# Channel-first copies of x and the context loaded from memory in place of TensorE transposes

**Profiler page.** One profiled execution on the slowest core, in us unless ns is written; L12 is line 12 of the kernel. 1 busy time (PEld: TensorE's weight loads), 2 busy tenths in 40 slices (PEclk: granted clock), 3 DMA queues, 4 the chain that ended last, 5 costly groups with the idle time before them and its releaser, 6 DMA issues.

```text
span 1555.6 us, 35564 instructions
## 1 busy us (share of the span) xinstructions
PE 1452.7 (93%) x11942; PEld 1243.8 (80%) x11943; DVE 838.2 (54%) x2128; ACT 719.3 (46%) x1200; POOL 613.7 (39%) x883
## 2 busy tenths in 40 slices
PE   2899999999999999689999999999999997999995
PEld 1677777777777787578888888888888886888885
DVE  3355655555555656254544544444445444777777
ACT  1455555566655545224444444444444442444443
POOL 0346656666666545411222222222222222444444
PEclk9799999999999999799999999999999999999998
DMA  5223333333333321131122221221221213555553
GB/s 151 62 96 110 116 110 116 122 113 113 115 117 110 103 76 59 66 122 53 59 68 60 62 68 54 68 65 56 68 64 58 68 57 133 171 170 170 170 170 116
DMA packets 110164, 151.65 MB, mean 97 GB/s; under 512 B 12908, under 2 KB 78066, under 8 KB 110066
## 3 DMA queue, kind: packets, MB, share of 16 engines
q1 hardware_dynamic: 88306, 106.19, 23.0%
q0 software_dynamic: 13056, 35.80, 6.3%
q10 hardware_dynamic: 8704, 8.39, 1.5%
HBM read 85.15 MB, written 65.18 MB: 97 GB/s over the span
## 4 chain that ended last, share of the span: by engine, by line
PE 57%; POOL 22%; issue 16%; DVE 2%; DMA 1%; ACT 1%; SPq 1%; POOLq 0%; DVEq 0%
PE ps L1104 35%; PE ps L1168 12%; POOL expert_rows L476 7%; PE ps L1122 5%; POOL wall L466 3%; POOL nrm L448 3%; POOL area L484 2%; POOL area L492 2%; PE ps L1155 2%; POOL nrm L452 1%; POOL nrm L450 1%; POOL nrm L445 1%; PE ps L997 1%; PE ps L1002 0%; DMA area<-in_wunits 0%
## 5 line engine op out<-in xcount | busy, mean ns | idle before, releaser
L1104 PE MATMUL ps<-area,wall 128*128 128x256 f16 x4992 | 579.5, 274 | 10.5 <-DVE area L869 6.9
L1104 PEld LDWEIGHTS ps<-area,wall 128*128 (+1 forms) x4992 | 486.7, 98 | 70.3 <-issue 11.2
L1168 PE MATMUL ps<-wall,area 128*128 x1728 | 200.5, 273 | 4.0 <-issue 2.8
L914 DVE SCALAR_TENSOR_TENSOR area<-area,ps 128x1024 f32<-128x1024 f32 x72 | 87.9, 1221 | 202.5 <-ACT area L644 202.4
L1168 PEld LDWEIGHTS ps<-wall,area 128*128 128x128 f16 x1728 | 167.6, 98 | 28.0 <-issue 8.9
L502 POOL TENSOR_TENSOR dest<-second,area 128x2 uint32<-128x2 uint32 x72 | 13.9, 194 | 407.1 <-ACT area L640 366.2
L507 POOL DMA_INDIRECT expert_out<-area,dest x144 | 140.0, 972 | 82.9 <-POOL dest L502 52.2
L636 ACT CAST area<-area 128x1024 f16<-128x1024 f32 x72 | 75.3, 1046 | 174.4 <-DVE area L908 174.4
L476 POOL DMA_INDIRECT expert_rows<-area,posr x128 | 126.3, 986 | 36.4 <-issue 35.6
L644 ACT ACTIVATE area<-ps 128x1024 f32<-128x1024 f32 x72 | 73.7, 1024 | 143.6 <-PE ps L1104 143.6
L911 DVE TENSOR_TENSOR area<-area 128x1024 f16<-128x1024 f32 x72 | 88.2, 1226 | 81.3 <-ACT area L636 81.3
(11 more groups left out here) (170 smaller groups left out, 2497.0 us busy)
## 6 DMA issues: line engine op xcount, KB each, us to landing
area<-expert_rows SPq DMA_DIRECT2D x72, 258.0 KB, 2.7
area<-expert_out SPq DMA_DIRECT2D x64, 256.0 KB, 4.0
area<-in_wunits SPq DMA_DIRECT2D x54, 256.0 KB, 2.8
area<-in_x SPq DMA_DIRECT2D x32, 256.0 KB, 2.8
area<-in_ctxt SPq DMA_DIRECT2D x32, 256.0 KB, 2.7
x_rows<-area SPq DMA_DIRECT2D x32, 256.0 KB, 2.1
x_cols<-area SPq DMA_DIRECT2D x32, 256.0 KB
area<-x_cols SPq DMA_DIRECT2D x32, 256.0 KB, 2.7
```

The lines of the kernel that those rows point to most:

```text
L914: v.scalar_tensor_tensor(out=tthg, in0=tthg, scalar=1.0, in1=g_ps, op0=ALU.add, op1=ALU.mult).then_inc(thg_s, 1)
L1104: last = mm(acc_ps[:, hch * TR:(hch + 1) * TR], wunit(e, w * DC + ch, pw, hch * P, (hch + 1) * P), xT[:, at:at + TR], start=ch == 0 and k ...
L1168: last = mm(ty_ps[:, h, :], thT[c.slot(2)][:, pa, at:at + P], wdown(ec, hch, pw), start=hch == 0 and k == 0, stop=hch == HC - 1 and k == 2)
```

**Old kernel.**

| what | value |
|---|---|
| median of 3 runs | 1554.69 us (1554.39 to 1555.62) |
| the profiled execution: time, span | 1557.44 us, 1555.6 us |
| TensorE busy over the span | 1452.7 us (93%) |
| TensorE, ScalarE, GpSimd busy in 300 to 400 us | 96.29, 58.06, 61.07 us |
| DMA rate in 300 to 400 us | 109 GB/s |
| TensorE's granted clock, 100 to 600 us | 1.00 of full speed |
| TensorE busy in 600 to 640 us | 34.72 of 40 us |
| the fp32 transposes (L971) | 384 in all, from 23.5 to 618.4 us |
| padding stores issued from | 24.01 us, the first weights at 29.07 us |
| DMA rate in 20 to 25, 25 to 30, 30 to 35 us | 4, 294, 228 GB/s |

**Computes.**

```python
# attn: with x (64,128,256)
Bu_proj = (x @ B_w.T) @ C_w.T
h = exclusive_scan(sigmoid(log_decay), Bu_proj)
x = layernorm(x + sigmoid(x @ gate_w.T + gate_b) * h)
# xattn: ctx (64,128,256), d = 256
Sim = (x @ w1)[:, :, None] + (ctx @ w2)[:, None, :] + einsum('bid,bjd->bij', x * w3, ctx) + b_sim
hq = softmax(Sim, 2) @ ctx
hc = softmax(max(Sim, 2), 1) weighted sum of x
x = layernorm(x + concat([x, hq, x * hq, x * hc]) @ W_qv + b_qv)
# ffn: top 2 of 8 experts by x @ router_w.T + bias, and a shared expert
x = layernorm(x + moe(x) + shared(x))
```

**Patch.** The host also lays x and the context out channel-first, in the order in which the transposes left them, and passes them as two more inputs. SyncE loads them into rings of three buffers, beside the row-first loads that remain. The x and context transposes, their ScalarE copies and their semaphores go; the readers wait for the loads instead, and waits that had held only through the removed work are written out.

```diff
@@ -70,7 +70,7 @@
     return ap.rearrange("p (s n) -> p s n", s=2)
 
 
-def build(nc, x, ctxt, Bw, CwT, gwT, gate_b, log_decay, w_sim, b_sim, W_qv, b_qv, rwT, ebias, wunits,
+def build(nc, x, ctxt, xT, cT, Bw, CwT, gwT, gate_b, log_decay, w_sim, b_sim, W_qv, b_qv, rwT, ebias, wunits,
           c_ident, c_tri, c_iota8, c_iotap, c_jrow, c_ereg, c_third, out, xs, ys, x2d, x2Td):
     with ExitStack() as stack:
         def sb(name, shape, dt=F32):
@@ -88,8 +88,8 @@
             return ps[:, i * 512:(i + n) * 512]
 
 
-        xT_ps, x1T_ps = bank(0), bank(0)
-        cT_ps, x2T_ps = bank(1), bank(1).bitcast(F16)
+        x1T_ps = bank(0)
+        x2T_ps = bank(1).bitcast(F16)
         gate_ps = bank(2).rearrange("p (s n) -> p s n", s=2)
         pc_ps, hc_ps = bank(2)[:, 0:2], bank(2)[:, 8:12]
         bp_ps = bank(3).rearrange("p (s n) -> p s n", s=2)
@@ -186,8 +186,8 @@
         a = Arena(area, 0, AREA)
         x_sb = a.ring(3, W2)
         c_sb = a.ring(4, W2)
-        xT_sb = a.take(W2)
-        cT_sb = a.ring(2, W2)
+        xT_sb = a.ring(3, W2)
+        cT_sb = a.ring(3, W2)
         th = a.take(W2)
         bpw = a.take(W2)
         gm = a.take(DC * 512).rearrange("p (c n) -> p c n", c=DC)
@@ -241,6 +241,8 @@
         k1_in, k2_in = sems("k1_in k2_in")
         x_in = [sem(f"x_in{i}") for i in range(3)]
         c_in = [sem(f"c_in{i}") for i in range(4)]
+        xT_in = [sem(f"xT_in{i}") for i in range(3)]
+        cT_in = [sem(f"cT_in{i}") for i in range(3)]
         w_in = [sem(f"w_in{i}") for i in range(2)]
         x2_out = [sem(f"x2_out{i}") for i in range(2)]
         x2T_out = [sem(f"x2T_out{i}") for i in range(2)]
...
@@ -331,9 +333,14 @@
             def load_c(p):
                 load(c_sb[p % 4], ctxt, p).then_inc(c_in[p % 4], 16)
 
+            def load_xT(p):
+                sp.dma_start(xT_sb[p % 3], xT[p]).then_inc(xT_in[p % 3], 16)
+
+            def load_cT(p):
+                sp.dma_start(cT_sb[p % 3], cT[p]).then_inc(cT_in[p % 3], 16)
+
             sp.dma_start(ident[:, :], c_ident).then_inc(k1_in, 16)
-            load_x(0)
-            load_c(0)
+            load_xT(0)
             for dst, src in [(Bw_sb, Bw), (CwT_sb, CwT), (gm[:, :, 0:D], gwT.rearrange("(c p) n -> p c n", p=P)),
                              (decay[:, 0, :], log_decay), (bias_in[:, 0:D], gate_b.partition_broadcast(3)),
                              (bias_in[:, D:2 * D], b_qv.partition_broadcast(3))]:
@@ -345,8 +352,14 @@
                              (ereg[:, :], c_ereg.partition_broadcast(P)), (rwT_sb[:, :, :], rwT.rearrange("(c p) e -> p c e", p=P)),
                              (ebias_sb[:, :], ebias.partition_broadcast(P)), (count[:, :], c_ereg.partition_broadcast(P))]:
                 sp.dma_start(dst, src).then_inc(k2_in, 16)
+            load_x(0)
+            load_cT(0)
+            load_c(0)
+            load_xT(1)
             load_x(1)
+            load_cT(1)
             load_c(1)
+            load_xT(2)
             load_x(2)
             load_c(2)
             sp.wait_ge(pad_s, 2)
@@ -363,7 +376,12 @@
                 if real(d):
                     sp.wait_ge(x2T_s, d + 1)
                     sp.dma_start(x2Td[d], x2T[d % 2]).then_inc(x2T_out[d % 2], 16)
+                if i >= 0 and real(i + 2):
+                    wait(sp, sim_mm, i)
+                    load_cT(i + 2)
                 if i >= 0 and real(i + 3):
+                    sp.wait_ge(gate_mm, i + 1)
+                    load_xT(i + 3)
                     sp.wait_ge(addx_s, i + 1)
                     load_x(i + 3)
                     wait(sp, hq_mm, i)
@@ -480,6 +498,7 @@
                     unit_lo(2 * i)
                 if real(a):
                     pool.wait_ge(gated_s, a + 1)
+                    pool.wait_ge(x_in[a % 3], 16 * turn(a, 3) + 16)
                     wait(pool, x1_s, a)
                     g.tensor_tensor(x1pre, th, x_sb[a % 3], ALU.add).then_inc(addx_s, 1)
                     norm_pool(pool, mv1, mv1_s, nrm1, ve1_s, rs1_s, mr1_s, nb1_s, x1_s, a)
@@ -532,7 +551,7 @@
                 s_.copy(wall[:, u, 0, :], stage[u % 2]).then_inc(whi_s, 1)
 
             for i in STEPS:
-                n, a, b, c, d = i + 1, i, i - 1, i - 2, i - 3
+                a, b, c, d = i, i - 1, i - 2, i - 3
                 if i >= 0:
                     for u in range(2 * i, min(2 * i + 2, UNITS)):
                         unit_hi(u)
@@ -552,13 +571,6 @@
                         last = s_.activation(two(aexp)[:, s, :], sim_ps[:, s, :], ACT.Exp, bias=nsmax[:, s:s + 1], scale=1.0,
                                              accum_out=rsum[:, s:s + 1])
                     last.then_inc(aexp_s, 1)
-                if real(n):
-                    act.wait_ge(xT_mm, n + 1)
-                    wait(act, gate_mm, n)
-                    s_.copy(xT_sb, xT_ps).then_inc(xT_s, 1)
-                    act.wait_ge(cT_mm, n + 1)
-                    wait(act, sim_mm, n - 1)
-                    s_.copy(cT_sb[n % 2], cT_ps).then_inc(cT_s, 1)
                 if real(b):
                     act.wait_ge(aT_mm, b + 1)
                     wait(act, hq_mm, b)
@@ -989,22 +1001,22 @@
                     return last
 
                 if real(a):
-                    pe.wait_ge(xT_s, a + 1)
+                    pe.wait_ge(xT_in[a % 3], 16 * turn(a, 3) + 16)
                     wait(pe, place_s, i - 3)
                     wait(pe, count_s, i - 3)
                     for s in range(2):
                         for ch in range(DC):
-                            last = mm(bp_ps[:, s, :], part(xT_sb, ch, s), gm[:, ch, D:2 * D], start=ch == 0, stop=ch == DC - 1)
+                            last = mm(bp_ps[:, s, :], part(xT_sb[a % 3], ch, s), gm[:, ch, D:2 * D], start=ch == 0, stop=ch == DC - 1)
                     last.then_inc(bp_mm, 1)
                     wait(pe, hc_s, b)
                     for s in range(2):
                         for ch in range(DC):
-                            mm(gate_ps[:, s, :], part(xT_sb, ch, s), gm[:, ch, 0:D], start=ch == 0, stop=False)
+                            mm(gate_ps[:, s, :], part(xT_sb[a % 3], ch, s), gm[:, ch, 0:D], start=ch == 0, stop=False)
                         last = mm(gate_ps[:, s, :], ones_b[0:3, :], bias_b[:, 0, :], start=False, stop=True)
                     last.then_inc(gate_mm, 1)
                 if real(d):
                     pe.wait_ge(xlo_s, d + 1)
-                    pe.wait_ge(cT_s, min(a + 1, NP))
+                    wait(pe, x2T_s, d)
                     row = xrow[d % 3][:, :, 0:D].bitcast(F16)
                     for s in range(2):
                         for k in range(2 * DC):
@@ -1013,11 +1025,12 @@
                 if real(b):
                     pe.wait_ge(qT_s, b + 1)
                     pe.wait_ge(x1T_s, b + 1)
+                    pe.wait_ge(cT_in[b % 3], 16 * turn(b, 3) + 16)
                     wait(pe, aexp_s, b)
                     wait(pe, vcol_s, b)
                     for s in range(2):
                         for ch in range(DC):
-                            mm(sim_ps[:, s, :], part(qT, ch, s), part(cT_sb[b % 2], ch, s), start=ch == 0, stop=ch == DC - 1)
+                            mm(sim_ps[:, s, :], part(qT, ch, s), part(cT_sb[b % 3], ch, s), start=ch == 0, stop=ch == DC - 1)
                     for s in range(2):
                         for ch in range(DC):
                             last = mm(s_ps[:, s:s + 1], part(x1T[b % 2], ch, s), wsim_sb[:, 0, ch:ch + 1],
@@ -1027,15 +1040,6 @@
                     pe.wait_ge(bpw_s, a + 1)
                     wait(pe, hqT_s, b)
                     mm(cum_ps, tri[:, :], bpw, start=True, stop=True).then_inc(cum_mm, 1)
-                if real(n):
-                    pe.wait_ge(x_in[n % 3], 16 * turn(n, 3) + 16)
-                    wait(pe, x1T_s, b + 1)
-                    wait(pe, qT_s, b + 1)
-                    pair_tr(xT_ps, x_sb[n % 3]).then_inc(xT_mm, 1)
-                    pe.wait_ge(c_in[n % 4], 16 * turn(n, 4) + 16)
-                    wait(pe, x2T_s, d + 1)
-                    wait(pe, cT_s, n)
-                    pair_tr(cT_ps, c_sb[n % 4]).then_inc(cT_mm, 1)
                 if real(d):
                     pe.wait_ge(x2T_s, d + 1)
                     pe.wait_ge(rw_s, 2)
@@ -1065,6 +1069,7 @@
                     qv(1).then_inc(qv_mm, 1)
                 if real(b):
                     pe.wait_ge(aT_s, b + 1)
+                    pe.wait_ge(c_in[b % 4], 16 * turn(b, 4) + 16)
                     wait(pe, gated_s, min(a + 1, NP))
                     for s in range(2):
                         for ch in range(DC):
@@ -1086,7 +1091,8 @@
                     mm(total_ps, ones_b[:, :], ohb[:, 1, :], start=False, stop=True).then_inc(rank_mm, 1)
                 if real(a):
                     pe.wait_ge(x1_s, a + 1)
-                    pe.wait_ge(xT_s, min(n + 1, NP))
+                    wait(pe, x1T_s, a)
+                    wait(pe, qT_s, a)
```

(9 more changed lines are left out.)

**Effect.** Change in run time: +0.56%.

The changed kernel takes 1565.55 us (1559.86 to 1567.52), beside 1554.54 us for the kernel before: a ratio of 1.0056, interval 1.004 to 1.0071. It is 11 us slower where 14 us less were forecast. The profiled execution took 1559.86 us, its span is 1558.0 us, so it shows a smaller loss than the median: 2.4 us of span.

The account below looks back on a forecast made before the run. Weight-loading steps were taken as bound by the loop through weight loads, ScalarE's conversions and its x2T copy; 10 us (context) + 5 (steps without weights) - 1 (start) = 14 us gained, giving 1541 us, range 1535 to 1547.

Parts of the forecast that it names:

- So the x transposes become waiting: In the 27 weight-loading steps, removing TensorE's 0.60 us x transposes only lengthens its wait for ScalarE's x2T copy, gaining nothing.
- The context's transposes: In about 24 full weight-loading steps, the context's transposes before the router matmuls come off the loop: 0.4 us each, 10 us.
- The steps without weights: In the last six steps TensorE doesn't wait, so all eight transposes go: 0.88 us each step, 5 us gained.
- The start: Five new loads, 1.25 MB, precede the padding stores and first weights, taking 4 to 5 us, of which 1 was charged.
- The named way to slower: Added traffic lands each of 27 weight loads 0.7 us later and the start pays 5 us: about 1563 us; slower 0.05.

**Why the prediction was wrong.**

The forecast was 1541 us, with a gain of 14 us; measured were 1565.55 us, 11 us more than before.

**The main cause: the clock.** In the steps that load weights, TensorE waits for ScalarE's copy of x2T before the router matmuls; before the change the x transposes stood ahead of this wait, the context's behind it. The change took both away and left a bare wait of 1.1 us, and behind it TensorE's granted clock fell to 0.50 (1.2 GHz) for some 3 us in 13 of 23 steps of the profiled execution. Each fall cost 1.69 us (periods of 19.85 against 18.16 us), 13 x 1.69 = 22 us in all; without them the span of 1558.0 us would be about 1536 us, an estimate from these periods. With the four x transposes put back into the wait as mere filling, the clock stayed at 1.00 in all 23 steps and the kernel took 1542.94 us, a ratio to the kernel before of 0.9912. With the same transposes put behind the wait, which kept its 1.0 to 1.2 us, one of 23 steps had a fall and the kernel took 1555.13 us. With ScalarE's copy of x2T moved ahead of its second weight conversion, so that the same TensorE program had hardly a wait there, no step had a fall and it took 1521.99 us. The Trainium skill (TensorE: Matmul & The Clock Gate, "HAM oscillation — how this bites in real kernels") describes a kernel whose waits for data drop the clock to half so that each burst of work begins slow. The trace agrees in kind, behind much shorter waits than that kernel's: 1.00 up to the wait, 0.50 at 302.2 to 304.2 us, 1.00 from 305.2 us.

**The step that failed** is "So the x transposes become waiting", taken as costing nothing. It was right about the path: the transposes of x were hidden behind ScalarE. With x alone loaded channel-first, the steps without a fall took 18.78 us, as before, and the kernel 1561.22 us, a ratio of 1.0037 (1.0015 to 1.0058). It was wrong that 0.60 us of hidden work and 0.60 us of standing still are the same: beside the wait, the work had kept the clock from falling. The clock had been 1.00 before the change and was left out of the sum as something that would stay so.

**The context's transposes: right, and a little too small.** 0.4 us per step was charged; the steps without a fall are 0.60 us shorter (18.76 to 18.16). The router matmuls used to begin 0.57 us after the copy of x2T ended (314.83 to 315.40) and now begin 0.06 us after it (300.14 to 300.20). The context alone, loaded channel-first, took 1544.59 us, a ratio of 0.9917.

**The steps without weights: right.** 0.88 us was forecast for each and 17.81 went to 16.93 us; only four of the six had transposes to lose, and 4.1 us came in all where 5 were charged.

**The start: not settled.** A loss of 1 us was charged for five loads ahead of the first weights; the router of step 3 came 1.4 us earlier. That is less than the start differs between executions: the running sum's matmul of step 2 began at 70.43 us in the changed kernel and at 73.10 us in the one with the transposes put back from step 3 on, whose program on TensorE is the same up to there.

**The named way to slower: wrong mechanism.** It had the weight loads land 0.7 us later, and its 1563 us lies near the measured time by chance. They landed 0.1 us later (2.9 against 2.8 us), and the kernel before with all 64 loads added and nothing removed took 1558.18 us, a ratio of 1.0007 (0.9996 to 1.0019).

**What stays open** is why one wait is followed by a fall and the next, of the same length, is not. In the changed kernel the falls came behind waits of 0.80 to 1.18 us, and waits of 0.93 to 1.15 us had none. The profiled execution was the fastest of its kernel; at 1.69 us a fall, the median's 5.7 us more would be three or four more falls, an estimate that no trace shows. The mean granted clock of the four timed runs goes the same way: 0.964, 0.962, 0.958 and 0.957, from the fastest to the slowest.

**What to carry to other kernels.**

Before taking work off an engine that the end doesn't wait for, ask what it will do in that time: on TensorE, work hidden in a wait can be what keeps the clock up, and removing it is a cost, not nothing. Read the granted clock in stretches of 1 us right behind a wait; a busy share near 100% hides a fall, which the granted clock and the duration of a known matmul show. The better change is to remove the wait as well, here by the order on ScalarE: with both, the kernel took 1521.99 us. The order alone, without the channel-first loads, was not measured.

**What was unexpected of the hardware.**

The clock fell behind waits of about 1.1 us, and the fall came after the wait was over, in the middle of dense work: 1.00 at 300.2 to 301.2 us, 0.57 in the next 1 us, 0.50 from 302.2 us. In another step it came sooner, with a mean of 0.75 already in the first 1.04 us (338.36 to 339.40 us). Waits of about this length were followed by a fall in 13 of 23 steps where the router matmuls came right behind them, and in one of 23 where four fp32 transposes stood between; with x alone channel-first, the context's transposes also between, it was two of 23, both behind waits of over 1.4 us. Each count is from one execution, and by their mean granted clock, other executions of the same kernels probably had more. Before the change even waits of 1.21 and 1.09 us, with the x transposes just ahead and the context's just behind, had no fall, and with the context alone channel-first a wait of 1.45 us, with the x transposes just ahead and the router matmuls right behind, had none. The four timed runs of the changed kernel spread by 7.7 us, those of the kernel before by 3.1 us; in a later comparison ten runs with x alone channel-first spread by 15.5 us, nineteen of the kernel before by 4.9 us. The Trainium skill (TensorE: Matmul & The Clock Gate, "What's actually happening") says of the slow matmuls at the start of a kernel that their number changes from run to run of the same kernel. The falls here lie in mid-kernel, and by the mean granted clock (0.957 to 0.964 in the changed kernel's four runs, 0.964 to 0.976 in the ten with x alone) they differ from run to run too.
